# A 64-wide attention sublayer moved into one block, with a reordered expert tail

## The edit

One block now holds the projections, heads and output product of a sublayer. The heads go in eight steps of four heads: scores of step i, values product of step i-2, transposes of step i-1. The discarded products at the start of the heads are gone, and the eight value products of the sublayer stand there. The first scores are issued ahead of the last unit's turning, and two output products ahead of or between the last products with the values. There are three banks for turned probabilities instead of two, and one for the head outputs instead of two; every fourth copy of turned probabilities is on ScalarE. Behind a self sublayer the un-normed residual is transposed, and the norm's factor is applied later. The mean square of such a norm is computed in the block before. In the last stage the weights of five experts are loaded earlier, the scatter-adds alternate between the output and a second tensor that is added to the output at the end, and each expert's second product is issued as two groups.

```diff
+def stage_wide_attention(nc, c, w, masked, bias, norm, fetch, awaited):
+    n = NB * FT // 2
...
+    units = [(j, t) for t in range(NT) for j in range(2)]
+    nu = len(units)
+    value_jobs = [(t, m * TOK) for t in range(NT) for m in range(INNER // TOK)]
+    on_vector, on_scalar = (0, 1, 4, 6), (2, 3, 5, 7)
+    scores = [c.ps[2], c.ps[3], c.ps[0], c.ps[1]]
+    def unit_bank(i, m):
+        return c.ps[4 + 2 * (i % 2) + m]
+    def turn_bank(h):
+        return c.ps[4 + h % 3]
+    outs = c.ps[7]
...
+            def value(i):
+                t, m = value_jobs[i]
+                if i >= 4:
+                    wait_value(i - 4)
+                else:
+                    pe.wait_ge(roped, nu - 1 + i // 2)
+                    pe.wait_ge(passed, nu - 1 + i // 2)
...
+            def score(k, p):
+                b, g, _ = place(k, 2 * p)
+                if k:
+                    pe.wait_ge(exped, 4 * (k - 1) + 2 * p + 2)
+                else:
+                    pe.wait_ge(tfree, 2 * nu if p else nu)
...
+            def turn(k):
+                for s in range(4):
+                    h = 4 * k + s
+                    pe.wait_ge(normed, h + 1)
+                    if h < 3:
+                        wait_value(4 + h)
+                    if h >= 3:
+                        last = h - 3
+                        if last % 4 == 3:
+                            pe.wait_ge(copied_last, last // 4 + 1)
+                        else:
+                            pe.wait_ge(copied, 3 * (last // 4) + last % 4 + 1)
...
+            def mix(k):
+                pe.wait_ge(copied, 3 * k + 3)
+                pe.wait_ge(copied_last, k + 1)
+                if k:
+                    pe.wait_ge(out_free, k)
+                else:
+                    wait_value(7)
...
+            def project(t, first, last):
+                if first == 0:
+                    pe.wait_ge(exped, 4 * (n - 1) + (t + 2) % 4 + 1)
+                if t < QT:
+                    pe.wait_ge(out_free, n // NB)
...
+            def unit_turned(k):
+                pe.wait_ge(roped, k + 1)
+                pe.wait_ge(passed, k + 1)
...
+            for i, (j, t) in enumerate(units):
+                if i >= 2:
+                    pe.wait_ge(roped, i - 1)
+                    pe.wait_ge(passed, i - 1)
+                for m in range(2):
+                    mm = pe.matmul(unit_bank(i, m)[:, :], (kv if j else c.xT)[:, t * P:(t + 1) * P],
+                                   (wk if j else wq)[:, m * 512:(m + 1) * 512], start=True, stop=True)
+                mm.then_inc(proj, 1)
+                if i:
+                    unit_turned(i - 1)
+            for i in range(n + 2):
+                if i < n:
+                    score(i, 0)
+                    if i == 0:
+                        unit_turned(nu - 1)
+                    if i < 2:
+                        for j in range(4 * i, 4 + 2 * i):
+                            value(j)
+                    score(i, 1)
+                if i == 1:
+                    value(6)
+                    value(7)
+                if 0 <= i - 2 < n:
+                    if i == n:
+                        project(0, 0, FT)
+                    if i == n + 1:
+                        project(1, 0, FT // 2)
+                    mix(i - 2)
+                if 0 <= i - 1 < n:
+                    turn(i - 1)
+            project(1, FT // 2, FT)
+            pe.wait_ge(out_free, n)
+            for t in range(QT, NT):
+                project(t, 0, FT)
+            norm.pe(pe, c)
...
+            for i in range(n + 1):
+                if i < n:
+                    for s in range(4):
+                        dve.wait_ge(scored, 4 * i + s + 1)
+                        dve.tensor_reduce(c.pair_nmx[:, i % 2, s, :], scores[s][:, :].rearrange("p (t k) -> p t k", t=QT),
+                                          AX.X, ALU.max, negate=True).then_inc(maxed, 1)
+                        if i == 1 and s % 2:
+                            value_out(4 if s == 1 else 6)
+                        if i == 0 and s == 1:
+                            value_out(0)
+                            value_out(1)
+                            invert(0, 0)
+                            invert(0, 1)
+                    if i:
+                        invert(i, 0)
+                        invert(i, 1)
+                if i:
+                    copy(i - 1, 0)
+                if i < n:
+                    invert(i, 2)
+                if i:
+                    copy(i - 1, 1)
+                if i < n:
+                    invert(i, 3)
+                if i:
+                    copy(i - 1, 2)
+            add_residual(dve, Chain(dve, chain_v), c, done, c.u, bias, None, norm)
...
+            for i in range(n + 2):
+                if i < n:
+                    for s in range(4):
+                        act.wait_ge(maxed, 4 * i + s + 1)
+                        if i >= 2:
...
+                        if i == 1 and s % 2:
+                            value_out(5 if s == 1 else 7)
+                        if i == 0 and s == 1:
+                            value_out(2)
+                            value_out(3)
+                if i >= 2:
+                    b, g, _ = place(i - 2, 0)
+                    act.wait_ge(mixed, i - 1)
+                    act.copy(c.oT[:, g:g + 2, b * S:(b + 1) * S],
+                             outs[:, :].rearrange("p (g q) -> p g q", g=2)).then_inc(out_free, 1)
+                if 0 <= i - 1 < n:
+                    act.wait_ge(turned, 4 * (i - 1) + 4)
+                    if i >= 2:
+                        act.wait_ge(mixed, i - 1)
+                    act.copy(c.probsT[:, 3, :], turn_bank(4 * (i - 1) + 3)[:, :]).then_inc(copied_last, 1)
+            norm.act(act, c)
...
-        elif self.root:
+        if self.later and self.kind == "rms":
             dve.wait_ge(v.sem, v.n)
             mean_square(dve, v, c, NT, self.kind)
-            rsqrt_steps(dve, v, c, NT)
-        elif not self.later:
+            if self.root:
+                rsqrt_steps(dve, v, c, NT)
+        if not self.later:
             norm_steps(dve, v, c, s, c.y, NT, self.kind, self.ready, stats=self.inner)
...
-            for k in range(SLOTS):
+            for k in range(EARLY, SLOTS):
...
             pool.wait_ge(stored, 32)
+            pool.wait_ge(cleared, 16)
             for e in range(E3):
                 pool.wait_ge(scaled, e + 1)
-                if e:
-                    pool.wait_ge(summed, 32 * e)
+                if e >= 2:
+                    pool.wait_ge(sums[e % 2], 32 * (e // 2))
                 for j, n in enumerate((P, spill)):
                     pool.indirect_dma_start(
-                        out=tokens_out, out_offset=bass.IndirectOffsetOnAxis(ap=got[0:n, e, j, D:D + 1].bitcast(I32), axis=0),
+                        out=odd if e % 2 else tokens_out,
+                        out_offset=bass.IndirectOffsetOnAxis(ap=got[0:n, e, j, D:D + 1].bitcast(I32), axis=0),
                         in_=y[0:n, e % 2, j, :], in_offset=None, bounds_check=B * S - 1, oob_is_err=False,
-                        compute_op=ALU.add).then_inc(summed, 16)
+                        compute_op=ALU.add).then_inc(sums[e % 2], 16)
+            for s in sums:
+                pool.wait_ge(s, 16 * E3)
+            pool.dma_start(tokens_out.rearrange("(n p) d -> p n d", p=P), odd.rearrange("(n p) d -> p n d", p=P),
+                           accum_op=ALU.add).then_inc(joined, 16)
...
             def expert_down(e):
                 if e >= 2:
                     pe.wait_ge(scaled, e - 1)
+                hs, d = hidden[:, (e % 2) * nf:(e % 2 + 1) * nf, :], expert_weights(c, SHARED + e)[2]
                 for f in range(nf):
                     pe.wait_ge(ehidden, e * nf + f + 1)
-                    h, d = hidden[:, (e % 2) * nf + f, :], expert_weights(c, SHARED + e)[2][:, f, :]
-                    pe.matmul(c.ps[4 + e % 2][:, 0:D], h[:, 0:P], d, start=(f == 0), stop=(f == nf - 1), skip_group_check=True)
-                    mm = pe.matmul(c.ps[4 + e % 2][0:spill, D:2 * D], h[:, P:CAP], d, start=False, stop=(f == nf - 1),
-                                   skip_group_check=True)
+                    pe.matmul(c.ps[4 + e % 2][:, 0:D], hs[:, f, 0:P], d[:, f, :], start=(f == 0), stop=(f == nf - 1),
+                              skip_group_check=True)
+                for f in range(nf):
+                    mm = pe.matmul(c.ps[4 + e % 2][0:spill, D:2 * D], hs[:, f, P:CAP], d[:, f, :], start=False,
+                                   stop=(f == nf - 1), skip_group_check=True)
                 mm.then_inc(edown, 1)
...
-                    stage_wide_qkv(nc, c, w, cross, scaled=not cross,
-                                   fetch={1: attention_loads(c, A, 2), 2: ff_loads(c, A, 1)}.get(k, ()))
-                    stage_wide_heads(nc, c, masked=not cross)
-
```

(148 more changed lines are left out.)

159 lines of the change are left out of this document (63 added, 96 removed), and 3 rows, old and new, of the table names.

## The program it belongs to

```python
# 16 heads of width 64; x: 4x256x128; twice per layer: self (ctx = x normed), then cross (ctx given)
def attention(x, ctx, Wq, Wk, Wv, Wo, bo, pe_q, pe_k, mask):
    q = apply_rope(heads(x @ Wq) * DH ** (-0.5), pe_q)
    k, v = apply_rope(heads(ctx @ Wk), pe_k), heads(ctx @ Wv)
    sim = einsum('bhid,bhjd->bhij', q, k)          # self: keys outside the mask to -max
    return einsum('bhij,bhjd->bhid', softmax(sim), v) @ Wo + bo
for l in range(2):
    x = attention(rmsnorm(x), rmsnorm(x), ...) + x
    x = attention(rmsnorm(x), ctx, ...) + x
    x = gelu(rmsnorm(x) @ ff_w1[l]) @ ff_w2[l] + x
...
# the end: 8 experts take up to 160 tokens each, two experts per token
eout = einsum('eci,eih->ech', silu(xg @ rg) * (xg @ ru), rd)
routed = zeros_like(xf).at[dispatch].add(eout * weight)
```

## The kernel as it stood

| what | value |
|---|---|
| time, median of 3 | 1461.46 us (1458.95 to 1463.76) |
| time of the profiled execution | 1462.55 us |
| its span | 1460.8 us |
| TensorE busy | 1271.7 us, 87% |
| VectorE busy | 913.6 us, 63% |
| ScalarE busy | 693.8 us, 47% |
| GpSimd busy | 287.4 us, 20% |
| mean granted TensorE clock | 0.961 of full speed |

### Profiler output for the unedited kernel

The page is one execution under the profiler, slowest core; times in us unless marked ns, Lnnn a source line. Parts: engine busy times, 40 slices in busy tenths (PEclk is TensorE's granted clock), DMA queues, the critical chain, the costliest instruction groups (busy, mean ns, idle before and its releaser), DMA issues. The chain is left out here.

```text
span 1460.8 us, 24901 instructions
## 1 busy us (share of the span) xinstructions
PE 1271.7 (87%) x8583; PEld 808.1 (55%) x8599; DVE 913.6 (63%) x2858; ACT 693.8 (47%) x1979; POOL 287.4 (20%) x588
## 2 busy tenths in 40 slices
PE   2888989999899999786888989999899999787896
PEld 1455656556556566443455656556556566444574
DVE  3656768577577676564755768577567676566521
ACT  0552266365475464253552266365376464353322
POOL 1000015134025053000000015135025043000334
PEclk9999999999999999898898999999999999899998
DMA  5300000100200000001400000100200000002331
GB/s 133 132 1 1 1 1 1 58 2 1 74 1 1 1 2 1 1 1 34 132 2 1 1 1 1 58 1 2 74 1 1 1 2 1 1 1 60 126 105 14
DMA packets 39793, 37.75 MB, mean 26 GB/s; under 512 B 3705, under 2 KB 33071, under 8 KB 39660
## 3 DMA queue, kind: packets, MB, share of 16 engines
q1 hardware_dynamic: 30972, 30.92, 6.8%
q10 hardware_dynamic: 6448, 3.24, 0.9%
q0 software_dynamic: 2240, 1.92, 0.8%
HBM read 33.62 MB, written 2.91 MB: 25 GB/s over the span
## 5 line engine op out<-in xcount | busy, mean ns | idle before, releaser
L1188 POOL TENSOR_SCALAR roped<-roped,pair_inv 128x256 f32<-128x256 f32 x352 | 162.7, 483 | 923.2 <-DVE pair_inv L1172 923.2
L1166 DVE TENSOR_REDUCE pair_neg_max<-bank 128x2 f32<-128x512 f32 x256 | 164.9, 686 | 101.6 <-PE bank L1121 101.6
L1200 ACT ACTIVATE roped<-bank,pair_neg_max 128x256 f32<-128x256 f32 x352 | 162.2, 473 | 89.5 <-DVE pair_neg_max L1166 89.4
L1179 DVE COPY probsT<-bank 128x512 f32<-128x512 f32 x256 | 164.0, 677 | 11.4 <-PE bank L1134 11.3
L1121 PE MATMUL bank<-kT,qT 64*128 64x256 f32 x1024 | 138.4, 389 | 1.7 <-PEq L670 1.2
L1145 PE MATMUL bank<-probsT,v_tok 128*64 128x256 f32 x1024 | 138.2, 392 | 0.0
L604 PE MATMUL bank<-iota,ones_bf 128*128 128x256 bf16 x848 | 113.0, 289 | 4.2 <-PEq L1989 4.2
L1121 PEld LDWEIGHTS bank<-kT,qT 64*128 64x128 f32 x1024 | 93.8, 187 | 31.2 <-ACT roped L1200 13.9
L1134 PE MATMUL bank<-ident,roped 128*128 128x128 f32 x704 | 97.9, 280 | 5.6 <-POOL roped L1188 5.6
L604 PEld LDWEIGHTS bank<-iota,ones_bf 128*128 128x128 bf16 x848 | 85.9, 104 | 27.7 <-issue 12.9
L1052 DVE TENSOR_REDUCE neg_max_heads<-bank 128x2 f32<-128x512 f32 x128 | 79.4, 683 | 34.7 <-PE bank L976 34.1
(11 more groups left out here) (344 smaller groups left out, 2177.3 us busy)
## 6 DMA issues: line engine op xcount, KB each, us to landing
w_attn<-in_L_xattn_Wq SPq DMA_DIRECT2D x4, 512.0 KB, 4.0
w_attn<-in_L_xattn_Wk SPq DMA_DIRECT2D x4, 512.0 KB, 4.9
w_attn<-in_L_xattn_Wv SPq DMA_DIRECT2D x4, 512.0 KB, 6.0
w_attn<-in_L_xattn_Wo SPq DMA_DIRECT2D x4, 512.0 KB, 7.3
w_attn<-in_L_xattn_cWq SPq DMA_DIRECT2D x4, 512.0 KB, 5.9
w_attn<-in_L_xattn_cWk SPq DMA_DIRECT2D x4, 512.0 KB, 6.3
w_attn<-in_L_xattn_cWv SPq DMA_DIRECT2D x4, 512.0 KB, 7.5
w_attn<-in_L_xattn_cWo SPq DMA_DIRECT2D x4, 512.0 KB, 9.2
```

The costliest lines, as they stand in the source:

```text
L1166: dve.tensor_reduce(c.pair_nmx[:, i % 3, u, :], scores[i % 2][u][:, :].rearrange("p (t k) -> p t k", t=QT), AX.X, ALU.max, negate=True).th ...
L1179: dve.tensor_copy(probs_turned(j, u), turns[u][:, :]).then_inc(copied, 1)
L1188: done = pool.tensor_scalar(p, p, c.pair_inv[:, i % 3, u, t:t + 1], 1.0, ALU.mult, ALU.mult)
L1200: ex = act.activation(probs(i, u)[:, t, :], scores[i % 2][u][:, t * S:(t + 1) * S], ACT.Exp, bias=c.pair_nmx[:, i % 3, u, t:t + 1], accum_ ...
```

## Measured

The kernel now needs 3.4% less time.

The changed kernel took 1411.41 us (median of four runs, 1410.23 to 1412.64) against 1461.24 us (four runs). The ratio is 0.9664, with a 95% interval of 0.9647 to 0.968: 50 us or 3.4% less.

A forecast was written before the change was run, and what follows sets the result against it. TensorE was taken to set the pace inside attention sublayers. 16 us from the sublayers and about 8 us from the expert end made 24 us, less 2 us for small stalls: 1439 us, range 1423 to 1453.

The forecast's parts named there:

- what merging gives back: Cross sublayers: value products add about 6.9 us, about 2.5 us returns from filler, first scores and drain; 4.4 us lost.
- the forecast 16 us from the sublayers: Attention sublayers: 8.4 us saved in self, 4.4 us lost in cross, net 4 us per layer over four layer passes.
- the length of a step: Attention heads: TensorE's work for two heads was held at 3.1 us, unchanged by the new order.
- The later norm: Self sublayer's tail: falls from 8.4 to about 3.5 us, since its eight value products leave it.
- The rival that didn't come: Heads: copies queued late stall each of 64 four-head steps 0.5 us, 32 us, giving 1469 us; chance of slower 0.04.
- the 2 us set aside for small stalls: Heads: 2 us taken off the 24 us sum of gains for small stalls.
- The expert tail: Expert stage's end: two scatter targets and regrouped second products, less a final add of 6 to 8 us, save about 8 us.

## Afterwards

### Why the prediction was wrong

The forecast was 1439 us with a range of 1423 to 1453; the kernel took 1411.4 us. The direction was right, the gain was more than twice the 22 us foreseen.

**Main cause of the outcome.** TensorE sets the pace of the eight attention sublayers, and the merged block gives it real work where it waited or ran discarded products. Its idle time and its discarded products in these sublayers fell from 86.7 to 50.9 us, which is 35.8 of the 47.9 us that they became shorter; the other 12.1 us are the needed products themselves, which take less time in longer runs, as told below. The order inside the block carries it: with the eight value products of a sublayer, their copies and the last unit's turning all put ahead of the first scores, the kernel took 1462.7 us instead of 1411.4 us, as long as the kernel before. With the three blocks put back it took 1464.7 us. The two losses, 51 and 53 us, overlap and may not be added: both contain the turning ahead of the first scores, which alone cost 12.6 us. No run moved the value products alone, so their share, about 39 us by the difference, is an estimate.

**The step that failed: what merging gives back.** The forecast saw that a cross sublayer takes in 6.9 us of value products, and let it recover 2.5 us from discarded products, first scores and drain, so that it would lose 4.4 us. It lost nothing: 92.65 us before, 92.51 after, with 7.3 us of value products inside, so it recovered 7.4 us. The trace of the kernel before shows where that was to be had: 2.7 us of discarded products at the start of the heads, 2.4 us of named waits in the heads and ahead of the output product, and 1.55 us at the last unit's turning. In the changed kernel 0.26 us of these are left; the rest of the account is shorter steps, and against it 1.5 us that the later norm costs a cross sublayer, both below. For the self sublayer the forecast was 8.4 us, 4.9 from its tail and 3.5 from front and heads. In the first one the tail gave 5.7 us and the rest 6.6; all four gave 12.4, 10.7, 11.7 and 12.4 us. The changed kernel's timeline names no wait from the first value product to the last output product of its first self and its first cross sublayer. So the forecast 16 us from the sublayers were 47.7.

**A term that was put at nothing: the length of a step.** The forecast held TensorE's work per head fixed, 3.1 us for two heads. In a cross sublayer four heads took 5.90 us where twice two heads took 6.20. Sixteen score records in a row take 1.93 us against 2 x 1.07 in two runs, and sixteen records of the product with the values 1.88 against 2 x 1.01; turnings gain nothing (2.09 against 2 x 1.03). With both runs cut in half again the kernel took 1425.2 us, 13.8 us more. That is half of the 27.6 us by which the forecast missed.

**What a wait did to the clock.** The forecast had no term for it. With the value products moved ahead, a wait of 1.99 us was followed by a stretch with a granted clock of 0.75, a mixture of the levels of 1.2 and 2.4 GHz, and the value products in it took 8.43 us instead of 7.03. That happened in two of the eight sublayers. The wait alone doesn't decide it: with only the turning moved, a wait of 2.03 us at the same place was followed by a clock of 1.00. Sixteen discarded products in each of three waits brought 7.3 of the 51 us back, but by the traces only 2.8 us of that inside the sublayers. The Trainium skill (TensorE: Matmul & The Clock Gate, "What's actually happening") says that the gate's default is the throttled state and that activity releases it; this trace agrees, 0.75 behind the wait and 1.00 in the same stretch with the wait filled. The kernel before had discarded products at the start of its heads, and its clock stood at 1.00 there; the changed kernel's does as well without them.

**The order across the last unit's turning** was not priced by itself. With the first scores behind that turning the kernel took 1424.0 us, 12.6 us more; the wait there grew from 0.81 to 2.03 us in the first self sublayer, and TensorE's idle time in the eight sublayers by 9.0 us.

**The later norm.** The forecast cut the tail of a self sublayer from 8.4 to about 3.5 us; counted the same way it became 2.7. But the tail isn't the whole price: with the norm put back ahead of the transposes only 4.9 us were lost in all, for 3.05 us more in each of four tails, since the next block no longer had to find the factor and multiply it in (90.97 instead of 92.5 us). And the mean square moved ahead of the boundary cost time: TensorE's wait in front of a self sublayer grew from 0.84 to 2.09 us behind the expert layer and from 0.81 to 1.49 behind a feed-forward. That this is the mean square is read from VectorE's rows; no run put it back.

**The rival that didn't come.** A stall of 0.5 us in each four-head step, from three turning banks and one output bank, was the way to a slower end; the 2 us set aside for small stalls were not needed either. All 1024 turnings of probabilities in the eight sublayers waited 0.7 us together, and the scores and the products with the values not at all.

**The expert tail** was forecast at 8 us and gave 7.6. From the first expert's scatter-add to the last one's it took 10.5 us less, as the experts follow one another in 4.1 instead of 5.6 us. The final add of 512 KB, which lands in 6.8 us, made the end behind that 7.4 us longer. The other 4.5 us lie ahead of the first scatter-add, which comes 70.4 instead of 74.9 us behind the stage's first discarded product. This last part isn't secure: in the six kernels of the experiments, which have the same expert stage, it was 70.4 to 74.4 us, and the stage took 113.1 to 117.2 us. No run took the earlier weights, the two targets or the regrouped product alone, so that the total came out near the forecast doesn't show that each term was right.

### What to carry to other kernels

Look for work that needs nothing the pipeline is still making, and give it to the pacing engine where the pipeline fills, not ahead of it: putting eight products, their copies and one turning ahead of the first scores cost 51 us, with not one product more to do. Count the discarded products and the named waits of every block together as what merging can win, and don't charge bubbles to the new order unless a chain of rows forces them. When steps are widened, let products of one shape stand in long runs, and price the shorter run from the trace: two runs of eight and one of sixteen are not the same time.

### What the runs showed of the hardware

- Score products (64 rows deep) and products with 64 output rows cost less in a long run: 16 score records 1.93 us against 2.14 in two runs, 16 records of the product with the values 1.88 against 2.02. Full 128 x 128 transposes cost the same either way, 2.09 against 2.06.
- Waits of 1.5 to 2.1 us were followed by a lower granted clock in some places and not in others. In the changed kernel the four self sublayers begin with eight projection records. Behind waits of 1.49 and 2.08 us these took 5.36 and 5.37 us at a clock of 0.69; behind waits of 1.49 and 2.09 us elsewhere they took 3.67 us at 1.00.
- Stages that an edit doesn't touch differ too: with the value products moved, 8 of the 54 us between the spans lay outside the sublayers, and the stretch ahead of the expert stage took 104.5 us at a clock of 0.87, against 100.3 us at 0.90. Whether the edit or the single execution is the cause of that stays open.
